# A causal attention and FFN kernel: late keys struck out by 32-row matmuls and spare rows, one ones column in V, packed inputs, the first quarter in halves

## What was changed

- The full-array masks go. `late_keys` writes them with four matmuls of 32 rows and 128 columns (4 x 32, strided) in the row group of the head: `hot` places a sub-block of 32 positions, `tri` holds the triangle of -1e30 inside a 32 x 32 block. The blocks of a tile that are late as a whole are struck out by the three spare rows, which were zero: on the side of the queries a one for earlier sub-blocks, on that of the keys -1e30. Diagonal matmuls read 32 rows, all others 29.
- Each `maxD` and `stD` is now an item of its own with its mask.
- V has one ones column, so `pv` has 17 columns of weights instead of 32.
- Wq, Wk, directions, identity and scale are one load on ACT, the FFN's small matrices another, Wv and Wo one on SP; identity and bf16 constants are two. The spare columns of `QT` are copied from the constants on POOL (`tail`), instead of three memsets.
- In the first quarter the power, the normalisation (now all on DVE) and the cut into parts are done in halves: tiles 0 and 1, then 2 and 3, and heads 0 to 3, then 4 to 7.
- `ZEROS` is 1 instead of 2: 28 matmuls instead of 56. `MERGE` and `BANKS` are new.

```diff
-ZEROS = 2
+ZEROS = 1
+NZ = 28
+SUB = 32
+NSUB = P // SUB
+TAIL = ROWS - MROW
+OPEN = MROW + 2
...
+    for i in range(NSUB):
+        hot[p, i, SUB * i + p % SUB] = 1.0
+    r, c = (p % SUB)[:, None], np.arange(SUB)[None, :]
+    tri = np.concatenate([np.where(c > r, NEG, 0.0), np.where(r > c, NEG, 0.0)], axis=1)
+    tail = np.zeros((P, 2, TAIL), np.float32)
+    tail[:, 1, 0:2] = 1.0
+    for k in range(1, NSUB):
+        tail[:, 0, 1 + k] = p // SUB < k
+        tail[:, 1, 1 + k] = np.where(p // SUB == k, NEG, 0.0)
...
-    for pair in (0, 2):
-        units += [("mk", c, pair), ("mk", c, pair + 1), ("maxD", c, pair), ("maxD", c, pair + 1)]
-    return units
+    return units + [("maxD", c, j) for j in range(HG)]
...
-MERGE = ("nnzznzzzzlwnzzlttkwlztzztlizztktguiimmmmxuuuzzgmmmimmmmmmmammmmmkzzzzzzmmmmmmiipdmmmmssmmmssumsssskk"
+MERGE = ("znzzzzzzzzznwwnnnnlttzzlttezzzzzzztegllzzzziktgtxiimiimmmmzzmzzzmummmmaggkmuubmmmmimmmemmpkdffsmumm"
...
-        V = sb("V", [P, NT, H, 32])
+        V = sb("V", [P, NT, H, HD + 1])
...
-            engine.dma_start(k_sb[:, :], consts).then_inc(ld_k, 16)
+            engine.dma_start(ident[:, :], eye).then_inc(ld_eye, 16)
             load_tokens(TPC, TPC, ld_x[2])
+            engine.dma_start(k_sb[:, :], consts).then_inc(ld_k, 16)
...
+                elif kind == "tail":
+                    q = item[1]
+                    pool.wait_ge(ld_k, 16)
+                    nc.gpsimd.tensor_copy(QT[:, q, :, :, MROW:ROWS],
+                                          tail[:, :, None, :].to_broadcast([P, 2, UNITS, TAIL])).then_inc(rows_ready, 1)
...
+                elif kind == "cut":
+                    g, us = item[1], slice(16 * item[1], 16 * item[1] + 16)
+                    src = by_unit(filled(("qk", 0))[:, 0:2 * NQ * TPC])[:, :, us, :]
+                    nc.vector.tensor_copy(first_hi[:, :, us, :], src).then_inc(first_hi_ready, 1)
+                    dve.wait_ge(first_hi_ready, g + 1)
+                    nc.vector.tensor_tensor(res[:, 0, :, us, :], src, first_hi[:, :, us, :], ALU.subtract).then_inc(v_free, 1)
...
-            def keys(c, j, half, first, n):
+            def keys(c, j, half, first, n, rows=OPEN):
                 b, g, _ = coords(c)
-                return R[32 * j:32 * j + 32, quarter(b, half), 1, g, first:first + n]
+                return R[32 * j:32 * j + rows, quarter(b, half), 1, g, first:first + n]
...
+            def late_keys(o, j, by):
+                at = o[:, :].rearrange("p (n i k) -> p n i k", n=TPC, i=NSUB)
+                for i in range(NSUB):
+                    nc.tensor.matmul(at[:, :, i, :], hot[32 * j:32 * j + 32, i, :],
+                                     tri[32 * j:32 * j + 32, by, None, :].to_broadcast([32, TPC, SUB]),
+                                     start=i == 0, stop=False)
...
-                elif kind == "mk":
-                    o = empty(item)
-                    pe.wait_ge(ld_k, 16)
-                    nc.tensor.matmul(o[:, :].rearrange("p (n k) -> p n k", k=P), ident16,
-                                     late16[:, None, :].to_broadcast([P, TPC, P]), start=True, stop=False)
...
                 elif kind == "maxD":
                     _, c, j = item
                     half = coords(c)[2]
-                    o = bank[BANK[item]]
+                    o = empty(item)
+                    pe.wait_ge(ld_k, 16)
+                    late_keys(o, j, 0)
                     rows_turned(c, half)
                     for n in range(TPC):
-                        last = nc.tensor.matmul(o[:, n * P:(n + 1) * P], queries(c, j, n), keys(c, j, half, n * P, P),
-                                                start=False, stop=n == TPC - 1)
+                        last = nc.tensor.matmul(o[:, n * P:(n + 1) * P], queries(c, j, n, ROWS),
+                                                keys(c, j, half, n * P, P, ROWS), start=False, stop=n == TPC - 1)
...
-                            last = nc.tensor.matmul(obank[32 * h:32 * h + 32, o:o + cols], V[:, at, HG * g + h, :],
+                            last = nc.tensor.matmul(obank[32 * h:32 * h + HD + 1, o:o + cols], V[:, at, HG * g + h, :],
```

More of the change, by code:

```diff
@@ L122, in streams @@
          "s": [x for c in range(NC) for x in score_units(c)],
-         "v": [], "o": [], "h": [("y0", LAST, 0), ("y0", LAST, 1)], "z": [("zeros", n) for n in range(28)]}
+         "v": [], "o": [], "h": [("y0", LAST, 0), ("y0", LAST, 1)], "z": [("zeros", n) for n in range(NZ)]}
     for c in range(NC):
@@ L176, in freed_by @@
 def freed_by(x):
-    if x[0] == "res":
+    if x[0] in ("res", "cut"):
         return "v"
-    if x[0] == "qk" and x[1]:
+    if x[0] == "qk":
         return None
@@ L186, in freeing @@
 def freeing(x):
-    if x[0] == "mk":
-        return ("maxD",) + x[1:]
-    if x[0] == "sk":
-        return ("stD", x[1], "D", x[2])
     if x[0] == "y0":
         return ("y",) + x[1:]
-    if x[0] == "qk" and x[1]:
-        return ("res", x[1])
+    if x[0] == "qk":
+        return ("res", x[1]) if x[1] else ("cut", 1)
     return x
@@ L205 @@
 V_FREE = {x: n + 1 for n, x in enumerate(x for x in ORDER if freed_by(x) == "v")}
+SHIFT = {x: n + 1 for n, x in enumerate(x for x in ORDER if x[0] == "rstd" and x[1])}
+STATS = [x for x in ORDER if x[0] == "stat"]
+MV = {x: n + 1 for n, x in enumerate(STATS)}
 RSTD = {x: n + 1 for n, x in enumerate(x for x in ORDER if x[0] == "rstd")}
-STATS = [x for x in ORDER if x[0] == "stat"]
-MV = {("rstd", p): max([n + 1 for n, x in enumerate(STATS) if min(x[1], 2) == p], default=0) for p in range(3)}
 A_FREE = {x: n + 1 for n, x in enumerate(x for x in ORDER if freed_by(x) == "a")}
@@ L221, in wait_ge, with stats_of, tiles_of, build @@
             self.engine.wait_ge(semaphore, value)
-def build(nc, x, Wq, Wk, Wv, Wo, scale, fast_b, w_fc, w_proj, u, v, gate, consts, out):
+def stats_of(x):
+    if x[1] == 0:
+        return [("stat",) + x[1:]]
+    return [("stat", q, h) for q in ((1,), (2, 3))[x[1] - 1] for h in range(2)]
+def tiles_of(x):
+    if len(x) == 3:
+        return slice(2 * x[2], 2 * x[2] + 2)
+    return slice(TPC, 2 * TPC) if x[1] == 1 else slice(2 * TPC, NT)
+def build(nc, x, w_fc, w_proj, u, first, lora, vo, eye, consts, out):
     f32, bf16 = mybir.dt.float32, mybir.dt.bfloat16
@@ L916, in _ @@
                         for n in range(TPC):
-                            last = nc.tensor.matmul(o[:, n * P:(n + 1) * P], keys(c, j, half, n * P, P),
-                                                    shifted(c, j, n * P, P), start=False, stop=n == TPC - 1)
+                            last = nc.tensor.matmul(o[:, n * P:(n + 1) * P], keys(c, j, half, n * P, P, ROWS),
+                                                    shifted(c, j, n * P, P, ROWS), start=False, stop=n == TPC - 1)
                     elif kind == "stA":
```

269 lines of the change are left out of this document (135 added, 134 removed).

## What the kernel has to compute

```python
def _L0_attn_ref(x, Wq, Wk, Wv, Wo, scale):
    q3 = (x @ Wq.T).reshape(Bb, Tt, H, 3).transpose(0, 2, 1, 3)
    k3 = (x @ Wk.T).reshape(Bb, Tt, H, 3).transpose(0, 2, 1, 3)
    v = (x @ Wv.T).reshape(Bb, Tt, H, HD).transpose(0, 2, 1, 3)
    q_on_dir = jnp.einsum('bhtd,hd->bht', q3, dirs)
    k_on_dir = jnp.einsum('bhtd,hd->bht', k3, dirs)
    scores = jnp.einsum('bhtd,bhsd->bhts', q3, k3) * scale + q_on_dir[..., :, None] * k_on_dir[..., None, :]
    causal = jnp.tril(jnp.ones((Tt, Tt), dtype=bool))
    scores = jnp.where(causal, scores, -jnp.inf)
    attn = jax.nn.softmax(scores, axis=-1)
    out = jnp.einsum('bhts,bhsd->bhtd', attn, v)
    return out.transpose(0, 2, 1, 3).reshape(Bb, Tt, Cc) @ Wo.T
def _L0_ffn_ref(x, fast_b, w_fc, w_proj, u, v, gate):
    h = _bitlinear(x, w_fc) + gate * (x @ v.T @ fast_b.T @ u.T)
    r = jnp.maximum(h, 0.0)
    return _bitlinear(r * r, w_proj)        # _bitlinear: weights made -s, 0 or s by row
xn = _layernorm(x)
x = x + _L0_attn_ref(xn, ...) + _L0_ffn_ref(xn, ...)
```

## The kernel as it stood

| | us |
|---|---|
| median of 3 runs (164.79 to 167.35) | 165.47 |
| the profiled execution | 164.64 |
| its span, first to last instruction | 162.4 |
| PE, DVE, ACT, POOL busy | 155.1, 113.8, 113.2, 42.9 |

### One profiled run, no edit

The page is one execution under the profiler, slowest core; times in us unless marked ns, Lnnn a source line. Parts: engine busy times, 40 slices in busy tenths (PEclk is TensorE's granted clock), DMA queues, the critical chain, the costliest instruction groups (busy, mean ns, idle before and its releaser), DMA issues.

```text
span 162.4 us, 3956 instructions
## 1 busy us (share of the span) xinstructions
PE 155.1 (95%) x1648; PEld 83.9 (52%) x1648; DVE 113.8 (70%) x261; ACT 113.2 (70%) x241; POOL 42.9 (26%) x58
## 2 busy tenths in 40 slices
PE   7698998999899999999999999999999999999993
PEld 2263655434247634344533268543574437557992
DVE  1976999399799979999999897976718820400232
ACT  1349860277979597979989863798998699597010
POOL 8520362041001092019700500018001063440000
PEclk9999999599999999999999999999999999999999
DMA  4930042001000119110000101101001000100112
GB/s 135 244 92 2 4 85 44 0 6 32 0 4 0 32 26 211 25 36 0 0 6 0 36 0 32 32 4 32 6 0 50 19 0 4 32 4 0 32 36 65
DMA packets 15661, 5.57 MB, mean 34 GB/s; under 512 B 10460, under 2 KB 15516, under 8 KB 15644
## 3 DMA queue, kind: packets, MB, share of 16 engines
q1 hardware_dynamic: 15264, 5.17, 13.8%
q10 hardware_dynamic: 380, 0.16, 0.4%
HBM read 1.91 MB, written 1.05 MB: 18 GB/s over the span
## 4 chain that ended last, share of the span: by engine, by line
PE 82%; ACT 10%; DMA 2%; POOL 1%; ACTq 1%; DVE 1%; issue 1%
PE obank L954 20%; PE bank L728 9%; PE bank L840 9%; PE bank L880 5%; PE bank L873 5%; PE bank L913 4%; PE obank L736 3%; ACT xn L588 3%; PE bank L847 3%; PE bank L888 2%; DMA Wk_sb<-in_L_attn_Wk 2%; PE bank L802 2%; PE bank L964 2%; PE bank L917 2%; ACT Pr L657 2%; PE bank L827 2%
## 5 line engine op out<-in xcount | busy, mean ns | idle before, releaser
L540 DVE TENSOR_REDUCE pm<-bank 128x1 f32<-128x512 f32 (+2 forms) x160 | 90.4, 629 | 11.0 <-PE bank L888 4.8
L657 ACT ACTIVATE Pr<-bank 128x512 f32<-128x512 f32 (+1 forms) x160 | 76.4, 582 | 13.1 <-PE bank L913 5.3
L954 PE MATMUL obank<-Pr,V 128*32 128x128 f32 (+3 forms) x576 | 36.9, 384 | 0.1
L565 DVE TENSOR_TENSOR x_sb<-bank,x_sb 128x256 f32<-128x256 f32 x8 | 3.4, 425 | 27.0 <-PE bank L997 27.0
L954 PEld LDWEIGHTS obank<-Pr,V 128*32 128x32 f32 x576 | 14.5, 109 | 10.3 <-issue 7.2
L433 POOL CAST QT<-nmax 128x16 bf16<-128x16 f32 x8 | 2.0, 255 | 67.3 <-DVE nmax L545 67.3
L840 PE MATMUL bank<-xnT,w1T 128*128 128x512 f32 x32 | 16.9, 620 | 0.6 <-ACT Pr L657 0.6
L440 POOL TENSOR_TENSOR r<-r 128x1024 f32<-128x1024 f32 x8 | 15.1, 1894 | 5.2 <-ACT r L661 5.2
L736 PE MATMUL obank<-zeros 128*128 128x512 bf16 x56 | 15.3, 417 | 1.0 <-POOL zeros L381 1.0
L728 PE MATMUL bank<-w2T,r 128*128 128x128 f32 x128 | 16.1, 279 | 0.0
L728 PEld LDWEIGHTS bank<-w2T,r 128*128 128x128 f32 x128 | 14.9, 192 | 1.1 <-issue 0.7
(11 more groups left out here) (117 smaller groups left out, 201.3 us busy)
## 6 DMA issues: line engine op xcount, KB each, us to landing
out_y<-x_sb SPq DMA_DIRECT2D x8, 128.0 KB, 1.8
x_sb<-in_L_attn_x SPq DMA_DIRECT2D x3, 256.0 KB, 4.8
wfc_sb<-in_L_ffn_w_fc SPq DMA_DIRECT2D x1, 256.0 KB, 4.4
wpj_sb<-in_L_ffn_w_proj SPq DMA_DIRECT2D x1, 256.0 KB, 2.8
k_sb<-in_consts SPq DMA_DIRECT2D x1, 140.0 KB, 2.6
x_sb<-in_L_attn_x ACTq DMA_DIRECT2D x1, 128.0 KB, 2.8
x_sb<-in_L_attn_x SPq DMA_DIRECT2D x1, 128.0 KB, 2.5
Qm<-QT SPq DMA_TRANSPOSE x6, 2.4
```

What stands on the lines that cost most here:

```text
L540: nc.vector.tensor_reduce(out=dst, in_=src, op=ALU.max, axis=AX.X).then_inc(v_free, 1)
L657: nc.scalar.activation(Pr[:, n % PSLOTS, j, 0:cols], src[:, 0:cols], ACT.Exp).then_inc(a_free, 1)
L954: last = nc.tensor.matmul(obank[32 * h:32 * h + 32, o:o + cols], V[:, at, HG * g + h, :], Pr[:, slot, h, first:first + cols], start=step = ...
```

## A guess before measuring

Limits differed by stretch: short chains and DVE in A, DVE in B, PE and then ACT in C, PE in D. Span 162.4 - 1.1 - 2.2 - 2.7 - 5.4 = 151.0 us, plus 2.2: 153.2; range 148.5 to 161.

## Measured

Run time went down by 7.7%.

The changed kernel takes 152.97 us (median of 4 runs, 152.01 to 158.28); the kernel before, measured beside it, took 165.67. The ratio is 0.923, 95% interval 0.914 to 0.932: faster by 7.7%. The forecast was 153.2. Its profiled execution took 153.44 us, with a span of 151.6.

A forecast was written before the change was run, and what follows sets the result against it.

The forecast's parts named there:

- A: Start to DVE's second `nmax`, 34.64 us, limited by chains of short steps and DVE: forecast -1.1 us.
- B: Second to sixth `nmax`, 73.97 us, bound by DVE: forecast -2.2 us, from one `oT` less and PE's relief.
- D: After the last `nmax`, 31.56 us, PE alone counts: forecast -5.4 us from masks, FFN products and moved PV steps.
- C: Sixth to last `nmax`, 22.23 us, PE without a free moment, then ruled by ACT: forecast -2.7 us.
- The masks: PE's full-array masks with diagonals, 28.2 us, become 32-row ones; four adjacent heads take 0.45 us: 17 us of PE saved.
- The wait behind the weights' products: In A, DVE's 2.43 us wait behind PE's eight `w1` products: about 1.6 us of it stays.
- Rival 1: ACT becomes the bound in B through more exponentials and one more ReLU: B 77.5 us, time 158; chance 0.10.
- 2 (clock): PE's clock falls more often with half the zeros and the masks gone: 158 to 160 us; chance 0.14.
- 3 (weight loads): Weights of the same row group don't load ahead, 10 us more of PE: 158.8 us; chance 0.05.
- 4: Slower: 29-row maxima and scores off the diagonal no longer share the array: 186 us; chance 0.04.
- 5: No gain, as waits lie in remaining dependencies while PE's freed time is idle: 163 to 166 us; chance 0.05.

The follow-up runs named there:

- e_weave: Changed kernel with the masks of up to four adjacent diagonal heads first, in turn sub-block by sub-block, then their diagonals head by head: 151.66 us, ratio 0.921.
- e_full: Changed kernel and its order, but one full-array mask matmul a head instead of four 32-row ones: 174.95 us, ratio 1.053 to the kernel before.
- e_pairs: Changed kernel with, for two adjacent diagonal items, both heads' masks issued first, then both heads' diagonals: 152.62 us, ratio 0.909 to the kernel before.
- e_pairs2: The same kernel as e_pairs, timed again with six runs instead of four: median 154.69 us, ratio 0.914 to the kernel before.
- e_b_masks2: Kernel before, in its old order, with only the new narrow masks and the spare columns copied on POOL: 165.30 us, ratio 1.006.
- e_b_zeros1: Kernel before with one zero matmul an item instead of two, 28 instead of 56: 168.01 us, ratio 1.026.
- e_wide: Changed kernel with 32 rows instead of 29 off the diagonal and V's weights of 32 columns instead of 17: median 156.11 us, ratio 0.933.
- e_quads: Changed kernel with the masks of up to four adjacent diagonal items issued first, then all their diagonals: 152.45 us, ratio 0.913 to the kernel before.
- e_loads: Changed kernel with the small inputs of `mix` as three loads on ACT instead of one: median 153.62 us, ratio 0.936 to the kernel before.

## Review

### Why the prediction was right, and which terms were not

**The total** was within 0.3 us, and by luck: the errors of the four stretches, -1.1, +1.1, +2.2 and -1.6 us, nearly cancel, and time less span was 1.8 us instead of 2.2. The sixth `nmax`, forecast at 105.3, came at 105.33 since the errors of A and B are equal; the last came at 127.03 instead of 124.8. What the forecast had right is that PE's time is the price in D, that B stays DVE's and C ACT's, and so that only a part of what PE saves shows.

**The masks** were mis-sized. "Four heads next to each other take 0.45" should have been 1.13 from first start to last, and 1.27 to the PV: the step from the spacing in the earlier trace rows to a head of eight assumed that other groups start beside it. The sixteen of the earlier trace rows stood four by four in the queue; behind a run of eight, only the next head starts beside the last four. PE's saving was 28.2 - 64 x 0.32 = 7.7 us, not 17. e_weave shows that the 14 ns can be had for the same 32 matmuls.

**Where the masks pay.** The sum booked masks and order as separate savings in C and D. The four corners at the full clock say otherwise. Old order, full masks: 163.1. New order, full masks: 174.1. Old order, narrow masks: no run at the full clock; at equal lower clocks 1.8 below the kernel before, so some 161.3. New order, narrow masks: 152.2. All edits but the masks cost 11, the masks alone give under 2 (and nothing in the median), both together give 11. "New order" is here the whole changed kernel but for the masks, so its 11 us hold the gains of the start too, and one full mask before each head in place of two before two. Full masks in pairs were not tried in the new order; that it needs narrow masks for its gain is shown only against full masks one by one.

**A**: -2.2 instead of -1.1. The first maximum came 1.3 us earlier than forecast; POOL waited 0.62 us for the constants, inside the bound. The wait behind the weights' products was forecast at 1.6 and is 1.47 at 24.74. Which of the halves did it was not tried; the packing gave 0.3 at most.

**B**: -1.1 instead of -2.2. DVE's busy time fell by 0.27 us, not 0.7: the `oT` did leave, and the durations of DVE's instructions add up to 0.6 us less, but neighbours overlap less, so half of that doesn't show. Its idle time fell from 4.70 to 3.87. Rival 1 (ACT) did not come: ACT is at 85% and DVE at 95%. But e_full shows that B's PE had far less room than "DVE is the bound" suggested, and e_pairs (B 72.06) that some was still PE's.

**C and D**: -7.5 together, forecast -8.1. The split was wrong because the last DVE `nmax` no longer marks the same place: PE does four heads of the last-but-one scores (125.2 to 127.25) and a PV step (0.77) before it, 2 us that the forecast had in D. With 0.32 a head the terms are, in D, masks 0.9, FFN 2.6, PV 1.6, moved 2.0: 7.1, measured 7.0. In C masks 1.5, FFN 1.7, PV 0.9, less the moved 2.0: 2.1, measured 0.5. There ACT rules, as said, but with 20.11 us of work in 21.70 and not 18.0. By this sum the FFN's five products, 4.3 us, and not the masks, are the largest part of D and C; no run moved them alone.

**Rivals.** 1: its price, by its own working, is 158.9 and not 158. 2 (clock): in the profiled run one low stretch at the start, 24.8 to 28.3, as before, and two runs had none; so it did not come in the median. It did come in one run of four, 158.28 us at a mean clock of 0.956, and in four of six of e_pairs2, and it is what both edits cost when made alone in the old order (e_b_masks2, e_b_zeros1). A low stretch costs some 1.5 us (before: 163.1, 164.6, 166.2). 3 (weight loads): masks of one row group with different weights start 60 ns apart (the row at 109.11), under the 94 ns of a load alone; refuted again. This is where the Trainium skill (TensorE: Matmul & The Clock Gate, Part 3, "What overlaps and what doesn't") has loads overlapping only between different row groups; the trace does not agree. 4: refuted by e_wide. 5: near to true for the masks alone in the median (e_b_masks2).

### What to carry to other kernels

Price a row-group matmul by what stands next to it in the queue: the same 32 matmuls, from first start to last, took 1.13 us head by head, 0.73 in pairs or fours and 0.44 in turn. Look at what comes behind them too, for the fastest issue did not make the fastest kernel. A chain that holds nothing but matmuls does not promise that cheaper matmuls shorten it: at the next bank another engine may be just as late, and the order must be able to use what comes free. Before counting filler matmuls as free, look at the granted clock of the runs without them and at what now stands behind them.

### What the runs showed of the hardware

- Eight matmuls in a row of one row group hold up the other groups: only two groups ran at once, 36 ns a matmul over four heads, against 14 ns in turn (e_weave), 14 in four runs of four and 19 in three (e_quads).
- Matmuls of different row groups start out of the order of the list: the first mask of head 2 at 109.36 us, before the second of head 1's four diagonals at 109.40.
- A full-array mask before each head costs its 0.32 us and the sharing behind it: the four diagonals of a head then take 0.33 us alone, where eight of two heads took 0.34. Four 32-row masks of one head alone take as long as one full mask, 0.32 us.
- Single memsets of 32 partitions on POOL took 0.7 us each; one copy of 320 elements over 128 partitions took 0.47.
- In the profiled run of e_loads, eleven zeros took 3.93 us, in the changed kernel 2.54: until 13.0 us each took 0.43, the pace of 1.2 GHz, and the first chunk's `nmax` came 2.8 us later. In that of e_pairs2 they took 4.35, and the first chunk's `nmax` came 2.6 us later than in e_pairs. In both the granted clock has no record before that time (13.0 and 13.3 us).
